# A two-stage layer kernel: tiles normalised and transposed inside the opening of its expert stage

## The diff under test

`residual` ends after the rows' means and deviations. `x`, means and deviations stay in a shared SBUF area (`arena`, the former adjacency tile), from which later buffers of `experts` are carved as well. `experts` makes `yT` itself, with three PSUM slots of its own (`ps_b`) in place of four. The queries no longer wait for the constant `mg16`. Cut to its core:

```diff
 # residual: removed
-            for t in range(2):
-                normal(t, t)
-            with dve.Fori(0, (T - 2) // SL) as i:
-                for s in range(SL):
-                    normal(SL * i + s + 2, (s + 2) % SL)
-                    lows(SL * i + s, s)
...
 # experts
+WITH = [()] + [(2 * m + 4, 2 * m + 5) for m in range(1, 8)]
+BEHIND = (20, 21, 22, 23, 24, 25)
+        SL = 3
 # TensorE
+                def turned(t):
+                    s = t % SL
+                    pe.wait_ge(S_["y"], t + 1)
+                    pe.wait_ge(S_["low"], t + 1)
+                    for c in range(KC):
+                        last = t_.transpose(ps_b[s][:, c * P:(c + 1) * P], y[s][:, c * P:(c + 1) * P], k.ident[:])
+                    last.then_inc(S_["tall"], 1)
-                def scores(g):
+                def scores(g, tiles=()):
...
+                            if tiles:
+                                for n in tiles[4 * t + h2]:
+                                    turned(n)
-                pe.wait_ge(S_["mgd"], 1)
-                for g in range(2):
-                    queries(g, range(H))
-                    statistics(g)
-                    deviations(g)
-                    scores(g)
+                for t in range(SL):
+                    turned(t)
+                pe.wait_ge(S_["low"], SL + G)
+                for n in range(H // 2):
+                    queries(0, range(2 * n, 2 * n + 2))
+                    if n == 1:
+                        turned(SL)
+                statistics(0)
+                turned(SL + 1)
+                deviations(0)
+                turned(SL + 2)
+                scores(0, WITH)
+                for n in range(H // 2):
+                    queries(1, range(2 * n, 2 * n + 2))
+                    for t in BEHIND[2 * n:2 * n + 2]:
+                        turned(t)
+                statistics(1)
+                deviations(1)
+                scores(1)
+                pe.wait_ge(S_["low"], SL + T)
+                pe.wait_ge(S_["mgd"], 1)
 # ScalarE: the same order, with high(t) where TensorE has turned(t)
+                def high(t):
+                    act.wait_ge(S_["tall"], SL + t + 1)
+                    s_.activation(yT[0][:, :, t * P:(t + 1) * P], ps_b[t % SL][:, 0:D].rearrange("p (c n) -> p c n", c=KC), ACT.Copy).then_inc(S_["high"], 1)
 # VectorE
+                def normal(t):
+                    dve.wait_ge(S_["tall"], t + 1)
+                    v.tensor_scalar(y[t % SL][:], rows.x[:, t, :], rows.mv[:, t, 0:1], rows.rstd[:, t:t + 1], ALU.subtract, ALU.mult).then_inc(S_["y"], 1)
+                def lower(t):
+                    dve.wait_ge(S_["high"], t + 1)
+                    at = slice(t * P, (t + 1) * P)
+                    v.tensor_tensor(yT[1][:, :, at], ps_b[t % SL][:, 0:D].rearrange("p (c n) -> p c n", c=KC), yT[0][:, :, at], ALU.subtract).then_inc(S_["low"], 1)
+                    if t + SL < T:
+                        normal(t + SL)
+                for t in range(SL):
+                    normal(t)
+                for t in range(2 * SL):
+                    lower(t)
...
                 invert(0)
-                topk(0, range(U // 2))
+                for m in range(U // 2):
+                    topk(0, range(m, m + 1))
+                    for t in range(2 * SL + 2 * m, 2 * SL + 2 * m + 2):
+                        lower(t)
+                for t in range(2 * SL + U, T):
+                    lower(t)
                 for t in range(G):
                     select(0, t)
```

More of the change, by code:

```diff
@@ L645, in _, with residual @@
                         last.then_inc(free, 1)
-def residual(nc, ctx, x, identity, keep, scratch_x1, yT, weights):
+def residual(nc, ctx, x, keep, scratch_x1, weights, rows):
     sb = lambda n, s, d=FP32: ctx.enter_context(nc.sbuf_tensor(n, s, d))
@@ L655, in residual @@
     cut = [NB * n // PARTS * B for n in range(PARTS)] + [T]
-    ident = sb("r_ident", [P, P])
-    xs = sb("r_xs", [P, T, D])
+    xs, mv, rstd = rows.x, rows.mv, rows.rstd
     flag = sb("r_flag", [P, T, H])
@@ L660, in residual @@
     rec = sb("r_rec", [P, T, H])
-    hv = sb("r_hv", [P, T, D])
-    ng = sb("r_ng", [P, T, D])
+    hv, ng = rows.hv, rows.ng
     st = sb("r_st", [P, T, 6])
[L664 to L669, removed]
     relu = sem("r_relu")
-    in_id, zeroed, stored = sem("r_inid"), sem("r_z"), sem("r_stored")
+    zeroed, stored = sem("r_z"), sem("r_stored")
     in_x = [sem(f"r_inx{n}") for n in range(PARTS)]
-    fl, num, div, added, neg, ex, x1_done, stats, scales, std, y_done, tr, high, low = (
+    fl, num, div, added, neg, ex, x1_done, stats, scales, std = (
         sem("r_fl"), sem("r_num"), sem("r_div"), sem("r_added"), sem("r_neg"), sem("r_ex"), sem("r_x1"), sem("r_stats"), sem("r_scales"),
-        sem("r_std"), sem("r_y"), sem("r_tr"), sem("r_high"), sem("r_low"))
+        sem("r_std"))
     with nc.Block() as block:
@@ L685, in _ @@
                     sp.dma_start(xs[:, cut[n]:cut[n + 1], :], x[cut[n] * P:cut[n + 1] * P, :].rearrange("(t p) d -> p t d", p=P)).then_inc(in_x[n], 16)
-            sp.dma_start(ident[:], identity).then_inc(in_id, 16)
             for n in range(PARTS):
@@ L764, in _ @@
             dve.wait_ge(scales, 2)
[L766 to L776, removed]
-            for t in range(2):
-                normal(t, t)
-            with dve.Fori(0, (T - 2) // SL) as i:
-                for s in range(SL):
-                    normal(SL * i + s + 2, (s + 2) % SL)
-                    lows(SL * i + s, s)
-            for t in range(T - 2, T):
-                lows(t, t % SL)
         @block.scalar
@@ L809, in _ @@
             s_.activation(rstd[:], rstd[:], ACT.Sqrt).then_inc(std, 1)
[L811 to L818, removed]
         @block.tensor
         def _(pe):
-            t_ = nc.tensor
             weights.tensor(pe)
[L824 to L838, removed]
 class Keep:
@@ L1057, in router_weights, with experts @@
     return steps
-def experts(nc, yT, scratch_x1, merge, up, k, out):
+def experts(nc, yT, scratch_x1, merge, up, k, rows, out):
     with ExitStack() as ctx:
@@ L1067, in experts @@
         qq = sb("f_qq", [P, H, GT])
-        qh = sb("f_qh", [P, H, GT], FP16)
         ql = sb("f_ql", [P, H, GT], FP16)
@@ L1072, in experts @@
         stdT = sb("f_stdT", [3 * H, GT], FP16)
-        stt = sb("f_stt", [P, U, 5])
-        facn = sb("f_facn", [P, U, 2])
         std = sb("f_std", [P, U])
@@ L1077, in experts @@
         fa2 = sb("f_fa2", [P, U, 2])
-        z = sb("f_z", [P, U, 2 * KEYS])
         zr = sb("f_zr", [P, 2, 2 * KEYS])
-        top = sb("f_top", [P, U, 2, TOP])
         idx = sb("f_idx", [P, U, 2, TOP], U16)
@@ L1094, in experts @@
         em = sb("f_em", [P, U, PAIRS], FP16)
-        wT = sb("f_wT", [2 * PAIRS, BLK, GT])
-        eT = sb("f_eT", [2 * PAIRS, BLK, GT], FP16)
         mg = sb("f_mg", [2 * PAIRS, 2, KR])
@@ L1103, in experts @@
         eb = sb("f_eb", [KR, KT * GT], U16)
-        oa = sb("f_oa", [KR, KT * GT // QUAD, EA, QUAD], FP16)
-        ob = sb("f_ob", [KR, EB, KT * GT], FP16)
+        SL = 3
+        oa = k.carve(0, [KR, KT * GT // QUAD, EA, QUAD], FP16)
+        z = k.carve(32768, [P, U, 2 * KEYS])
+        ob = k.carve(49152, [KR, EB, KT * GT], FP16)
+        wob = [k.carve(57344, [KR, EB, KT * GT], FP16), ob]
+        hh = k.carve(65536, [P, G, EB, P])
+        wT = k.carve(73728, [2 * PAIRS, BLK, GT])
+        eT = k.carve(77824, [2 * PAIRS, BLK, GT], FP16)
+        qh = k.carve(80384, [P, H, GT], FP16)
+        top = k.carve(84480, [P, U, 2, TOP])
+        stt = k.carve(79872, [P, U, 5])
+        facn = k.carve(80192, [P, U, 2])
+        y = [hh[:, 0, 2 * n:2 * n + 2, :].rearrange("p b n -> p (b n)") for n in range(SL)]
         near = [sb(f"f_near{n}", [KR, KT * GT], FP16) for n in range(2)]
         digit = sb("f_digit", [KR, BY_ACT + 1])
-        wob = [sb("f_wob0", [KR, EB, KT * GT], FP16), ob]
-        hh = sb("f_hh", [P, G, EB, P])
         x1 = sb("f_x1", [P, G, D])
@@ L1118, in experts @@
             "top", "pool", "csum", "esum", "sel", "arg", "expd", "wgtd", "masked", "mstep", "tr", "trout", "mrg", "whd",
-            "oh", "ostep", "ones0", "wlow", "near", "hot", "digit", "copied", "sct", "prod", "fin", "inner", "gelu", "res", "resd", "mgd")}
+            "oh", "ostep", "y", "tall", "high", "low", "ones0", "wlow", "near", "hot", "digit", "copied", "sct", "prod", "fin", "inner", "gelu", "res", "resd", "mgd")}
         in_up = sem("f_inup")
@@ L1289, in _ @@
                 pe.nop().then_inc(S_["gelu"], 2 * QUAD)
-                pe.wait_ge(S_["mgd"], 1)
-                for g in range(2):
-                    queries(g, range(H))
-                    statistics(g)
-                    deviations(g)
-                    scores(g)
+                pe.nop().then_inc(S_["low"], SL)
+                pe.nop().then_inc(S_["tall"], SL)
+                for t in range(SL):
[18 more added lines that the diff above has]
+                pe.wait_ge(S_["low"], SL + T)
```

(49 more changed lines are left out.)

## The program it belongs to

```python
x = x + gnn(layernorm(x), adj, W_w, W_b, a)        # graph attention, 8 heads of 32, then elu
y = layernorm(x)                                   # what the change moves: y, transposed
q = (y @ Wq.T + bq).reshape(b, s, 8, 128)
q = layernorm(q) * ln_g + ln_b
s0 = einsum('bshq,eq->bshe', l2norm(q[..., :64]), l2norm(keys0))   # 128 keys each
s1 = einsum('bshq,eq->bshe', l2norm(q[..., 64:]), l2norm(keys1))
sc0, ix0 = top_k(s0, 16); sc1, ix1 = top_k(s1, 16)
fs, pos = top_k((sc0[..., :, None] + sc1[..., None, :]).reshape(b, s, 8, 256), 16)
fi = take_along_axis((ix0[..., :, None] + ix1[..., None, :]).reshape(b, s, 8, 256), pos)
act = gelu(einsum('bsd,bshkd->bshk', y, expert_down[fi]))
out = x + einsum('bshk,bshko->bso', act * softmax(fs), expert_up[fi])
```

## Where the time went without the edit

| what | value |
|---|---|
| median of 3 runs | 1617.21 us (1616.74 to 1625.33) |
| profiled execution | 1620.06 us, span 1618.2 us |
| VectorE busy | 1403.6 us, 87% |
| TensorE busy (matmul) | 1297.8 us, 80% |
| ScalarE busy | 1086.4 us, 67% |
| GpSimd busy | 570.6 us, 35% |
| granted TensorE clock over the span | 0.806 |

### One profiled run, no edit

The page is one execution under the profiler, slowest core; times in us unless marked ns, Lnnn a source line. Parts: engine busy times, 40 slices in busy tenths (PEclk is TensorE's granted clock), DMA queues, the critical chain, the costliest instruction groups (busy, mean ns, idle before and its releaser), DMA issues.

```text
span 1618.2 us, 52015 instructions
## 1 busy us (share of the span) xinstructions
PE 1297.8 (80%) x19515; PEld 1048.9 (65%) x19515; DVE 1403.6 (87%) x5976; ACT 1086.4 (67%) x1662; POOL 570.6 (35%) x836
## 2 busy tenths in 40 slices
PE   3856799999999997116878898887898887898645
PEld 2534699999999997103444765765765765765544
DVE  5575699999999997886799999999999999999844
ACT  2765799888888983334347668669668679668531
POOL 0110000000000001700256766766766766766650
PEclk9965799999999999555656777788777798777767
DMA  7989221121212211311000000000000000000000
GB/s 188 161 204 261 94 89 47 49 87 47 89 47 65 71 47 46 99 65 34 1 1 2 15 13 5 16 15 2 16 15 2 16 15 2 16 15 1 15 14 8
DMA packets 36357, 80.62 MB, mean 50 GB/s; under 512 B 7515, under 2 KB 26510, under 8 KB 35981
## 3 DMA queue, kind: packets, MB, share of 16 engines
q1 hardware_dynamic: 27544, 53.27, 9.6%
q0 software_dynamic: 3744, 22.14, 7.1%
q10 hardware_dynamic: 4820, 1.85, 0.5%
HBM read 85.22 MB, written 13.95 MB: 61 GB/s over the span
## 4 chain that ended last, share of the span: by engine, by line
PE 25%; DVE 18%; ACT 5%; issue 4%; POOL 0%; DVEq 0%; DMA 0%; POOLq 0%; ACTq 0%
PE f_psb L1266 5%; PE f_psz L72 5%; PE f_psb L1256 4%; PE f_pss L1169 3%; DVE f_idx L1488 2%; PE f_psq L72 2%; PE f_psz L1195 2%; DVE f_zr L1477 2%; DVE f_idx L1483 2%; DVE f_oa L1557 2%; DVE f_top L1481 2%; DVE f_top L1473 2%; PE f_psb L1218 1%; DVE f_ob L1534 1%; DVE f_cr L1508 1%
## 5 line engine op out<-in xcount | busy, mean ns | idle before, releaser
L528 ACT ACTIVATE g_amask<-yT,g_nv 128x1664 fp8e4<-128x1664 f32 x256 | 407.5, 1670 | 50.7 <-PE g_acc L606 41.7
L606 PE MATMUL g_acc<-g_xo,g_amask 128*128 128x132 f16 (+1 forms) x3584 | 216.3, 216 | 3.8 <-DVE g_amask L577 2.8
L606 PEld LDWEIGHTS g_acc<-g_xo,g_amask 128*128 128x128 fp8e4 x3584 | 203.6, 96 | 4.2 <-DVE g_amask L577 3.0
L698 POOL TENSOR_SCALAR r_flag<-adjd 128x208 f32<-128x208 f32 x1 | 0.9, 932 | 495.3 <-POOLq L503 495.3
L606 PE MATMUL g_acc<-g_xo,adjT 128*128 128x66 f16 x4576 | 168.2, 193 | 7.9 <-DMA g_nv<-negv 7.9
L561 DVE TENSOR_SCALAR g_dmask<-yT,g_nv 128x1664 fp8e4<-128x1664 f32 x160 | 166.1, 1081 | 0.0
L606 PEld LDWEIGHTS g_acc<-g_xo,adjT 128*128 128x128 fp8e4 x4576 | 151.2, 97 | 8.4 <-DMA g_nv<-negv 8.4
L577 DVE SCALAR_TENSOR_TENSOR g_amask<-g_amask,adjT 128x832 uint32<-128x832 uint32 x128 | 130.6, 1020 | 12.2 <-ACT g_amask L528 12.0
L606 PE MATMUL g_acc<-g_xo,g_dmask 128*128 128x132 f16 (+1 forms) x2176 | 134.9, 206 | 0.0
L1256 PE MATMUL f_psb<-f_wob,f_oa 92*128 92x32 f16 x1664 | 90.7, 188 | 48.9 <-DVE f_oa L1557 47.9
L606 PEld LDWEIGHTS g_acc<-g_xo,g_dmask 128*128 128x128 fp8e4 x2176 | 127.2, 96 | 0.0
(11 more groups left out here) (265 smaller groups left out, 3419.1 us busy)
## 6 DMA issues: line engine op xcount, KB each, us to landing
yT<-in_adj POOLq DMA_DIRECT2D x25, 831.8 KB, 10.7
g_xo<-scratch_x SPq DMA_DIRECT2D x16, 858.0 KB, 6.1
yT<-scratch_u SPq DMA_DIRECT2D x16, 832.0 KB, 4.5
f_x<-scratch_x SPq DMA_DIRECT2D x26, 128.0 KB, 2.1
out<-f_x SPq DMA_DIRECT2D x25, 128.0 KB, 1.7
scratch_x<-wqT SPq DMA_DIRECT2D x6, 429.0 KB, 12.4
p_xs<-in_x SPq DMA_DIRECT2D x3, 768.0 KB, 7.8
r_xs<-in_x SPq DMA_DIRECT2D x3, 768.0 KB, 7.4
```

Of the source, the lines that this page charges most:

```text
L528: ins = s_.activation(buf[n][:, c, :], ub[s], ACT.Sign, bias=nv[s][:, UNIT * j + c:UNIT * j + c + 1], scale=-1.0, saturate=False)
L606: return t_.matmul(acc[s][:, b, at:at + cols], weights, moving, start=first, stop=False, skip_group_check=True)
```

## A guess before measuring

VectorE was taken to set the end: the first search gains about 20 us, but group 1's late queries put the selection at 828.7 against 818.50. The end moves by about 10 us, to 1627 us, range 1619 to 1633.

## Measured

Change in run time: +0.87%.

The changed kernel takes 1633.24 us (median of six runs, 1630.78 to 1637.42) against 1619.86 us for the kernel before (six runs, 1616.74 to 1625.33). The ratio is 1.0087, 95% interval 1.0068 to 1.0105: slower by 13.4 us between the medians. The profiled execution after is the quickest of the six, 1630.78 us, 2.5 us under the median, with a span of 1629.0 us against 1618.2; so the two profiled executions lie 10.8 us apart at the end, not 13.4.

The account below looks back on a forecast made before the run.

Parts of the forecast that it names:

- The end moves by about 10 us: Whole kernel: with group 1's work later on every engine, the end comes about 10 us later, at 1627 us.
- the selection at 828.7: VectorE's selection for group 0: last query eviction near 815 plus 13.7 us, giving 828.7 against 818.50 before.
- The first search was put at 760.7: VectorE's first search: near 760.7 instead of 780.55, a gain of about 20 us.
- The queries were to begin near 738: Group 0's queries: only two tiles needed before them, so a start near 738 instead of 758.8.
- The last query eviction was put at about 815: Group 1's queries: held for tile 23, then four heads and two tiles; last eviction about 815 against 804.84.
- 13.7 us were taken over unchanged: From group 1's last query eviction to VectorE's selection: 13.7 us, the same as before the change.
- every engine's work on group 1 moves with it, so the end moves: Behind the selection: all engines' group 1 work shifts with it, so the end shifts by about 10 us.
- VectorE stands still for about 15 us: VectorE ahead of the selection: idle for about 15 us, the selection coming at 828.7.
- Searches end about 807.5: VectorE's group 0 searches: 760.7 + 37.5 + 7 x 1.33 of tile work between steps, ending about 807.5.
- near 808: Tile 23, in front of group 1's last four query heads: normalised only behind the eighth search, near 808.
- The way to the other side: Shorter hold at tile 23: selection behind the last tile at 812, about 6 us earlier, 1611 us; faster by over 0.5% 0.1.

## Afterwards

### Why the prediction was right in kind and too small in size

**The main cause, shown.** The changed kernel is slower because tiles were put in TensorE's and ScalarE's order between the score steps of group 0 and the query heads of group 1, while VectorE normalises those tiles only between its searches (eight steps of `topk`) and behind them. TensorE then waits for VectorE, 22.4 us in eight waits (17.2 us between the score steps, 5.1 between the query heads), and group 1's queries end 12.6 us later than before (start of the last eviction, ScalarE's copy out of PSUM, 816.89 against 804.30). GpSimd prepares group 1 ahead of group 0's candidate sums, and so VectorE, which had been 18.3 us early, stood still for 16.96 us and began its selection at 832.19 instead of 818.50, 13.7 us late. With the same twenty tiles turned in one run behind the selection, where no query or score waits for them, the kernel took 1623.61 us instead of 1633.24, and its ratio to the kernel before was 1.0012 (0.9997 to 1.0027). With only tiles 23 to 25 moved behind the last query heads it took 1626.61 us: the placement of these three tiles carried about half of the loss. TensorE's wait for tile 23, in front of the last four heads, is 4.02 us of that; group 1's statistics also ran faster in that execution, by 2.1 us.

**"The end moves by about 10 us": right in mechanism, too small.** The prediction added 10 us to 1617.21 us and said 1627, with a range up to 1633. Measured were 1633.24 us, a loss of 13.4 us. The step that failed is the sum that put the selection at 828.7: it came at 832.19, 3.5 us later. Three of its terms were too small:

- The first search was put at 760.7 and came at 762.23. The queries were to begin near 738 and began at 739.18: VectorE's first normalisation in the new stage began at 736.43 instead of 734.35, and 1.27 us of that were a wait at the stage's beginning.
- The last query eviction was put at about 815 and ended at 817.39: those 1.5 us, and 0.9 us more in the heads themselves. Their cost was taken as ScalarE's pace of 1.08 us a head. But the first two heads behind the wait for tile 23 were late from TensorE: their twelve matmuls took 2.77 us, at a granted clock of 0.55 from 809.6 to 816.0 us, where twelve of the same had taken 1.47 us just before that wait.
- From that eviction to the selection 13.7 us were taken over unchanged from the kernel before. It took 14.8 us. The 32 statistics matmuls of group 1 took 5.85 us instead of 4.75, at a granted clock of 0.61 over that stretch against 0.76.

Another 2.65 us of the distance is the base: the prediction started from the median 1617.21 us of three runs, and six runs gave 1619.86.

This account is of one execution, the quickest of six. In the profiled executions of the three experiments, whose stage begins in the same way, the first search came at 765.13, 765.96 and 765.14, which would make the first term 4.4 to 5.3 us too small. And the step "every engine's work on group 1 moves with it, so the end moves" held only roughly: between the two profiled executions the selection moved by 13.7 us and the end by 10.8. So it is partly chance that the 13.7 us at the selection and the 13.4 us between the medians agree.

**"VectorE stands still for about 15 us" ahead of the selection: held.** 16.96 us were measured; the prediction's own sum, from 812 to 828.7, makes it 16.7.

**"Searches end about 807.5", tile 23 "near 808": held.** The eighth search ended near 808.9, and the operation that normalises tile 23 started at 809.22; the shift is the later first search.

**The way to the other side, that TensorE's hold at tile 23 is shorter than read and the kernel comes out at 1611 us: did not come.** The hold was 4.02 us, and even without it, with tiles 23 to 25 behind the last heads, the kernel took 1626.61 us: the waits between the score steps of group 0 remain. With no tile between them either, group 1's queries began at 777.78 instead of 800.21. That estimate also let the selection start behind the last tile, as if group 1 were no condition for it.

**Is it GpSimd's order?** The profile names GpSimd as the releaser of the long wait. With group 0's sums formed ahead of group 1's preparation the selection started at 817.94 with no wait, and 16.91 us of waits came back at two later places of the same engine; the time was 1637.37 us, no less than the changed kernel's. The wait belonged to group 1's queries being late, and they hold ScalarE too: the exponentials of group 0 stand in its order behind group 1's scores.

**Where the early start went, even without the coupling.** The 18.3 us by which the first search is earlier are tile work postponed, not removed: six of 26 tiles are done by then, and VectorE is busy for 1402.5 us in all against 1403.6 before. Run together behind the selection, the twenty tiles took VectorE from 811.9 to 829.0, about 17 us, and the first search of group 1 began at 829.25 against 828.06 before. In that order nothing was won. VectorE's idle time ahead of the first search, which the change might have filled, is still 17.96 us; no run put more tiles there, so whether an order of this work exists that wins stays open.

What else stays open is how much of a later opening reaches the end. In the profiled executions the first output store came 13.9 us later than before (917.76 against 903.83) and the last only 10.8 us later (1617.89 against 1607.10). From the first to the last store it took 703.3 us before and 700.1 in the changed kernel; it took 705.0, 702.4 and 706.4 with GpSimd's order changed, with tiles 23 to 25 later, and with the tiles in one run. These 6 us of spread, in single executions, have no cause shown.

### What to carry to other kernels

Work that fills one engine's gaps should not stand, in the instruction order of other engines, ahead of something urgent: here each tile woven in tied TensorE and ScalarE to the pace of the engine that feeds the tile. Before weaving, find for each woven item the instruction of the feeding engine that makes it ready. Where that instruction comes later than the urgent work of the other engines could, put the item behind that work. And when a wait names an engine that is itself waiting, take the name as the place of the wait, not as its cause.

### What the runs showed of the hardware that was not expected

The same 32 small matmuls (statistics of group 0, fp32 weights, three columns), behind the same queries, took 3.89 us in one execution of the changed kernel and 6.34, 6.70 and 6.76 us in those of the three experiments, whose stage begins in the same way. The timelines of TensorE of the changed kernel and of the one with the tiles in one run:

```profile
750.45 3.89 PE L1127 MATMUL f_pss<-rsq,f_qq 128*128 128x3 f32 x32 [1.36 <-ACT f_qq L1299]
```

```profile
750.50 6.76 PE L1127 MATMUL f_pss<-rsq,f_qq 128*128 128x3 f32 x32 [1.35 <-ACT f_qq L1300]
```

The granted clock of these two stretches, in windows laid over them:

```profile
750.40:754.40 4.00, 3.95 (x40) 3.96 (x41) 0.00 (x0) 0.00 (x0) 2.13 (x1) 0.94 0.01 2
```

```profile
750.50:757.30 6.80, 6.80 (x39) 6.80 (x40) 0.00 (x0) 0.00 (x0) 2.12 (x1) 0.52 0.00 1
```

The column before the last two is the clock: 0.94 of full speed, nearly all at the upper level of 2.4 GHz, against 0.52, nearly all at 1.2 GHz, though TensorE was working in almost all of either stretch (the number behind the comma). The Trainium skill, "TensorE: Matmul & The Clock Gate", Part 1, says that the gate follows how busy the array was, on a count that does not begin with the kernel, so that the place of a change of level differs between runs. The four executions agree in that the level at the same place differs, 0.94 against 0.52 here. The profile's busy share does not tell the two apart (3.95 of 4.00 us against 6.80 of 6.80), so why the level differed they do not show. It is worth 2.5 to 2.9 us in these matmuls, and with that most of the distance between the first searches: 762.23 in the profiled execution of the changed kernel, 765.13, 765.96 and 765.14 in the other three. So starts were compared from the first search on, not from the beginning of the program.
